# Attention with one score product, queries on partitions, and P scaled on GpSimd and transposed on TensorE

**Profiler page.** One profiled execution on the slowest core, in us unless ns is written; L12 is line 12 of the kernel. 1 busy time (PEld: TensorE's weight loads), 2 busy tenths in 40 slices (PEclk: granted clock), 3 DMA queues, 4 the chain that ended last, 5 costly groups with the idle time before them and its releaser, 6 DMA issues.

```text
span 6564.4 us, 90104 instructions
## 1 busy us (share of the span) xinstructions
PE 6157.1 (94%) x28761; PEld 4512.7 (69%) x28762; DVE 3220.5 (49%) x5122; ACT 2006.3 (31%) x3112; POOL 1682.1 (26%) x1104
## 2 busy tenths in 40 slices
PE   7988888888888799879999999999999999999998
PEld 6877333333333388768888888888888888888887
DVE  4423777777777577642223333333333333334555
ACT  2221444444444344311112232322222222222110
POOL 0012455555555533332210000000000000001222
PEclk9999788888888899889999999999999999999999
DMA  3344222222222233346333444443334333334555
GB/s 138 132 159 124 70 57 49 57 57 56 53 53 57 74 131 130 115 133 201 110 121 135 138 150 142 144 146 137 134 134 137 137 134 134 137 113 164 211 206 195
DMA packets 317222, 804.77 MB, mean 123 GB/s; under 512 B 70817, under 2 KB 108865, under 8 KB 316385
## 3 DMA queue, kind: packets, MB, share of 16 engines
q1 hardware_dynamic: 193632, 387.27, 19.1%
q0 software_dynamic: 65776, 223.12, 10.3%
q10 hardware_dynamic: 57744, 193.49, 7.6%
HBM read 596.49 MB, written 231.37 MB: 126 GB/s over the span
## 4 chain that ended last, share of the span: by engine, by line
PE 57%; DVE 0%; issue 0%; ACT 0%; POOL 0%; DVEq 0%; POOLq 0%
PE e_gu L113 12%; PE e_gu L115 12%; PE e_gu L114 12%; PE e_y_ps L115 6%; PE e_y_ps L113 6%; PE e_y_ps L114 6%; PE e_xt_ps L1611 3%; PE e_at_ps L1649 1%; DVE e_y_out L1573 0%; DVE e_y_out L1564 0%; DVE e_xt_lo L128 0%; DVE e_at_lo L128 0%; DVE e_act L1583 0%; ACT e_act L1511 0%; ACT e_xt_hi L1480 0%
## 5 line engine op out<-in xcount | busy, mean ns | idle before, releaser
L626 ACT ACTIVATE a_pt<-a_s,a_mbc 128x512 f32<-128x512 f32 x1024 | 648.7, 686 | 829.7 <-PE a_s L760 826.4
L1583 DVE TENSOR_TENSOR e_act<-e_act,e_gu 128x512 f32<-128x512 f32 x209 | 143.4, 686 | 1385.9 <-ACT e_act L1511 1385.9
L657 DVE CUSTOM_DVE_ANT_0 a_junk<-a_s,a_bias 128x512 bf16<-128x512 f32 x1024 | 670.0, 677 | 289.1 <-PE a_s L742 281.8
L742 PE MATMUL a_s<-a_ks,a_qs 96*128 96x512 f32 x1024 | 599.8, 603 | 222.0 <-DVE a_mx L657 190.1
L113 PE MATMUL e_y_ps<-e_w_hi,e_at_hi 128*128 128x512 f32 x1672 | 672.9, 402 | 7.3 <-DVE e_at_lo L128 7.3
L113 PE MATMUL e_gu<-e_w_hi,e_xt_hi 128*128 128x512 f32 x1712 | 677.5, 396 | 0.0
L115 PE MATMUL e_gu<-e_w_lo,e_xt_hi 128*128 128x512 f32 x1712 | 668.1, 390 | 0.0
L114 PE MATMUL e_gu<-e_w_hi,e_xt_lo 128*128 128x512 f32 x1712 | 666.5, 389 | 0.0
L115 PE MATMUL e_y_ps<-e_w_lo,e_at_hi 128*128 128x512 f32 x1672 | 655.4, 392 | 0.0
L114 PE MATMUL e_y_ps<-e_w_hi,e_at_lo 128*128 128x512 f32 x1672 | 650.8, 389 | 0.0
L113 PE MATMUL e_gu<-opening_w_hi,e_xt_hi 128*128 128x512 f32 x1632 | 646.6, 396 | 1.9 <-DVE e_xt_lo L128 1.9
(11 more groups left out here) (223 smaller groups left out, 11213.2 us busy)
## 6 DMA issues: line engine op xcount, KB each, us to landing
opening_raw<-in_w SPq DMA_DIRECT2D x408, 512.0 KB, 4.5
y_rows<-e_y_out ACTq DMA_DIRECT2D x145, 512.0 KB, 2.7
a_qs<-q_parts SPq DMA_DIRECT2D x192, 256.0 KB, 4.9
q_parts<-q_q_out POOLq DMA_DIRECT2D x64, 512.0 KB, 2.9
opening_x<-h_rows POOLq DMA_DIRECT2D x64, 512.0 KB
e_base<-base_rows ACTq DMA_DIRECT2D x64, 512.0 KB, 6.4
y_rows<-h_rows SPq DMA_DIRECT2D x48, 512.0 KB, 4.3
q_x_in<-in_x SPq DMA_DIRECT2D x32, 512.0 KB, 3.5
```

The costliest lines, as they stand in the source:

```text
L626: done = nc.scalar.activation(pt[:, kt, 2 * (g % 2) + v, :], s2[g % 2][:, v, :], ACT.Exp, bias=mbc[:, batch, kt:kt + 1], scale=SCALE)
L657: nc.vector.tensor_tensor_reduce(out=junk[:, n % 2, :], in0=s1[n % 2][:, :], in1=bias[:, n % ST, :], scale=1.0, scalar=-3.0e38, op0=ALU.ad ...
L742: nc.tensor.matmul(s1[n % 2][:, :], qs[slot][0:D3, n // ST, qt * P:(qt + 1) * P], ks[slot][0:D3, :], start=True, stop=True).then_inc(s1_re ...
L1583: nc.vector.tensor_tensor(act_sb[:, :], act_sb[:, :], gu[:, 1, :], ALU.mult).then_inc(act_ready, 1)
```

**Old kernel.**

- time, median of 3 (lowest to highest): 6558.78 us (6555.44 to 6560.46)
- the profiled execution: span: 6564.4 us
- attention's own matmuls, first and last start: 645.9 us and 2224.5 us
- busy over the whole span: PE, DVE, ACT, POOL: 94%, 49%, 31%, 26%
- L657 DVE mask and maximum, 128x512: 1024 times, mean 677 ns, and 81 ns to read the accumulator
- L626 ACT exponential, 128x512: 1024 times, mean 686 ns
- L673 DVE reciprocal, 128x128, four in a step: 66 in 400 us of attention, 946 ns each
- L682 DVE scaling of the output, 128x512: 17 in the same 400 us, 4081 ns each
- L1561 DVE copy from PSUM, 128x512 (experts): 145 times, mean 692 ns
- L956 ACT cast from PSUM, 128x1024 (output projection): 32 times, mean 1014 ns

**Computes.**

```python
# x, ctx: 8 x 512 x 1024 f32; 32 heads of 32 columns in 8 groups, 4 heads share one group's K and V
q = X @ Wq.T + bq                 # -> b, group, r, query, 32
k = encoder_output @ Wk.T + bk    # -> b, group, key, 32
v = encoder_output @ Wv.T + bv
scores = jnp.einsum('bgrqd,bgkd->bgrqk', q, k) / jnp.sqrt(jnp.float32(HD))
scores = jnp.where(causal_mask[None, None, None, :, :], -jnp.inf, scores)
scores = jnp.where(padding_mask[:, None, None, None, :], -jnp.inf, scores)
w = jax.nn.softmax(scores, axis=-1)
out = jnp.einsum('bgrqk,bgkd->bgrqd', w, v)
...
x = x + jnp.tanh(g_xattn[0]) * (out @ Wo.T + bo)
x = x + jnp.tanh(g_ffn[0]) * ffn(layernorm(x))   # RMS norm, 32 experts, top 4, and a shared expert
```

**Patch.** Scores are computed once, with queries on partitions. VectorE's one pass over a score tile adds the mask, scales it by -32^-0.5, writes it to SBUF (`sm`) and gives the least value of each query; ScalarE takes the exponential in place and sums each row; VectorE inverts the four sums of a head; GpSimd scales the head's P in place (`normalise`, four tensor_scalar of 128x512); TensorE transposes it in 16 blocks of 128x128 into PSUM (`tp`); ScalarE and VectorE copy one half each to `pt`; the product with V is as before, one step later. The unit of order is now a head ("item"): scores run three items ahead of the transposes, exponentials two, the scaling one. The second scores, the mask's matmul, the maxima's transpose, rows and transfers, the sums by GpSimd and by ones, and the scaling of the output are gone. The low part of the output weights moves from VectorE to GpSimd. Lines taken out are those of `attention` above and are not repeated.

```diff
...
+        sm = [t.sb(f"sm{s}", [P, ST, SEQ], F32) for s in range(RING)]
+        least = t.sb("least", [P, RING, ST], F32)
+        rsum = t.sb("rsum", [P, RING, ST], F32)
+        total = t.sb("total", [P, RING, ST], F32)
+        pt = [t.sb(f"pt{s}", [P, ST, HPG, SEQ], F32) for s in range(2)]
+        w_raw = t.sb("w_raw", [P, DM], F32)
...
+        tp = [t.ps(f"tp{s}", [P, 2, SEQ]) for s in range(2)]
+        pv = [t.ps(f"pv{s}", [P, SEQ]) for s in range(2)]
...
+                def normalise(i, r):
+                    pool.wait_ge(r_ready, i * HPG + (r + 1))
+                    carry(pool, ticks)
+                    for n in range(ST):
+                        nc.gpsimd.tensor_scalar(sm[r][:, n, :], sm[r][:, n, :], rsum[:, r, n:n + 1], 1.0, ALU.mult,
+                                                ALU.mult).then_inc(p_norm, 1)
...
                 def step(i, quarter, slot):
+                    for r in range(HPG):
+                        k, head = item(i, r, 1)
+                        if within(k, STEPS):
+                            normalise(k, head)
+                        if slot == RING - 1 and r == 0 and within(i + 1, STEPS):
+                            row_of_batch((quarter + 1) // 2, quarter * 2 + 4)
+                            for n in range(ST):
+                                pool.wait_ge(s1_least, i * NQ + (NQ - ST + n + 1))
+                                addend(n)
+                    for c in chunks(i):
+                        pool.wait_ge(w_hi, c + 1)
+                        nc.gpsimd.tensor_tensor(w[1][:, c, :], w_raw[:, :], w[0][:, c, :].bitcast(F32), ALU.subtract)\
+                            .then_inc(w_lo, 1)
                 in_fours(pool, STEPS, step)
...
+                def exponentials(i, r, n):
+                    act.wait_ge(s1_least, i * NQ + (r * ST + n + 1))
+                    carry(act, ticks)
+                    nc.scalar.activation(sm[r][:, n, :], sm[r][:, n, :], ACT.Exp, bias=least[:, r, n:n + 1], scale=-1.0,
+                                         accum_out=total[:, r, n:n + 1]).then_inc(p_exp, 1)
+                def left_keys(i, r, slot):
+                    act.wait_ge(tp_ready, i * (2 * HPG) + (2 * r + 1))
+                    after(act, pv_ready, (i - 1) * ST)
+                    carry(act, ticks)
+                    nc.scalar.copy(pt[slot % 2][:, 0:2, r, :], tp[0][:, :, :]).then_inc(pt_left, 1)
...
+                    for r in range(HPG):
+                        k, head = item(i, r, 2)
+                        for n in range(ST):
+                            if n == 2:
+                                left_keys(i, r, slot)
+                            if within(k, STEPS):
+                                exponentials(k, head, n)
...
+                def masked(i, r, n):
+                    dve.wait_ge(s1_ready, i * NQ + (r * ST + n + 1))
+                    if n == 0:
+                        after(dve, tp_ready, (i - 1) * (2 * HPG) + (2 * r + 2))
                     carry(dve, ticks)
+                    nc.vector.tensor_tensor_reduce(out=sm[r][:, n, :], in0=s1[n % 2][:, :], in1=bias[:, n, :],
+                                                   scale=-SCALE, scalar=3.0e38, op0=ALU.add, op1=ALU.min,
+                                                   accum_out=least[:, r, n:n + 1]).then_inc(s1_least, 1)
+                def invert(i, r):
+                    dve.wait_ge(p_exp, i * NQ + (r * ST + ST))
+                    nc.vector.reciprocal(rsum[:, r, :], total[:, r, :]).then_inc(r_ready, 1)
+                def right_keys(i, r, slot):
+                    dve.wait_ge(tp_ready, i * (2 * HPG) + (2 * r + 2))
+                    after(dve, pv_ready, (i - 1) * ST)
                     carry(dve, ticks)
+                    nc.vector.tensor_copy(pt[slot % 2][:, 2:4, r, :], tp[1][:, :, :]).then_inc(pt_right, 1)
+                def values_out(i, half, slot):
+                    dve.wait_ge(pv_ready, i * ST + ST)
+                    after(dve, o_stored[slot % 2], half * 16)
                     carry(dve, ticks)
+                    nc.vector.tensor_copy(o_out[:, slot % 2, :], pv[slot % 2][:, :]).then_inc(pv_out, 1)
...
+                    for r in range(HPG):
+                        if r > 0:
+                            right_keys(i, r - 1, slot)
+                        elif within(i - 1, STEPS):
+                            right_keys(i - 1, HPG - 1, slot + 1)
+                        if r == 0 and within(i - 2, STEPS):
+                            values_out(i - 2, quarter * 2 + (slot - 2) // 2, slot)
+                        if slot == RING - 1 and r == 1 and within(i + 1, STEPS):
+                            dve.wait_ge(bias_ready, quarter * ST + 2 * ST)
+                        for n in range(ST):
+                            k, head = item(i, r, 3)
+                            if within(k, STEPS):
+                                masked(k, head, n)
+                            if n == 0:
+                                k, head = item(i, r, 1)
+                                if within(k, STEPS):
+                                    invert(k, head)
...
+                def scores(i, r, slot, n):
+                    after(pe, s1_least, i * NQ + (r * ST + n - 1))
+                    nc.tensor.matmul(s1[n % 2][:, :], qs[slot % 2][:, r, n * P:(n + 1) * P], ks[slot % 2][:, :],
                                      start=True, stop=True).then_inc(s1_ready, 1)
+                def transposes(i, r, kt):
+                    if kt == 0:
+                        pe.wait_ge(p_norm, i * NQ + (r * ST + ST))
+                        after(pe, pt_left, i * HPG + r)
+                    elif kt == 2:
+                        after(pe, pt_right, i * HPG + r)
+                    for n in range(ST):
+                        done = nc.tensor.transpose(tp[kt // 2][:, kt % 2, n * P:(n + 1) * P],
+                                                   sm[r][:, n, kt * P:(kt + 1) * P], ident[:, :])
+                    if kt % 2 == 1:
+                        done.then_inc(tp_ready, 1)
+                def values(i, quarter, slot, kt):
+                    pe.wait_ge(pt_left if kt < 2 else pt_right, i * HPG + HPG)
+                    if kt == 0:
+                        pe.wait_ge(v_in[slot % RING], quarter * 16 + 16)
+                        after(pe, pv_out, i - 1)
                     for r in range(HPG):
+                        done = nc.tensor.matmul(pv[slot % 2][r * HD:(r + 1) * HD, :], vs[slot % RING][:, kt, :],
+                                                pt[slot % 2][:, kt, r, :], start=kt == 0, stop=kt == ST - 1,
+                                                tile_position=(0, r * HD))
+                    done.then_inc(pv_ready, 1)
...
                 def step(i, quarter, slot):
+                    for r in range(HPG):
+                        k, head = item(i, r, 3)
+                        if r == 1 and within(i + 1, STEPS):
+                            pe.wait_ge(qk_in[(slot + 1) % 2], (quarter * 2 + (slot + 1) // 2) * 96 + 96)
+                        for n in range(ST):
+                            if within(k, STEPS):
+                                scores(k, head, slot if r == 0 else slot + 1, n)
+                            transposes(i, r, n)
+                        if within(i - 1, STEPS):
+                            values(i - 1, quarter + (slot - 1) // RING, slot - 1, r)
...
```

More of the change, by code:

```diff
@@ L445, in _, with attention @@
                 in_pairs(pe, BATCH, step)
-def attention(nc, q_parts, k_parts, v_rows, mask_s, mask_st, mask_b, mask_b_col, o_cols, wo_t, w):
+def attention(nc, q_parts, k_parts, v_rows, mask_s, mask_b, o_cols, wo_t, w):
     with ExitStack() as ctx:
@@ L460, in attention @@
         STEPS = BATCH * GROUPS
-        SLOTS4 = 4
+        RING = 4
         NQ = HPG * ST
-        GR = 2 * ST
-        D3, ROWS = 3 * HD, 3 * HD + 2
+        D3 = 3 * HD
         ident = t.sb("ident", [P, P], F32)
[L466 to L470, removed]
@@ L471, in attention @@
-        ms_raw = t.sb("ms_raw", [P, ST, SEQ], U8)
-        mst_raw = t.sb("mst_raw", [P, ST, SEQ], U8)
+        qs = [t.sb(f"qs{s}", [D3, HPG, SEQ], F32R) for s in range(2)]
+        ks = [t.sb(f"ks{s}", [D3, SEQ], F32R) for s in range(2)]
+        vs = [t.sb(f"vs{s}", [P, ST, HD], F32) for s in range(RING)]
         ms = t.sb("ms", [P, ST, SEQ], BF16)
-        mst = t.sb("mst", [P, ST, SEQ], BF16)
         mb_raw = t.sb("mb_raw", [P, BATCH, SEQ], U8)
-        mb = t.sb("mb", [P, BATCH, SEQ], BF16)
+        mb = t.sb("mb", [P, SEQ], BF16)
@@ L488, in attention @@
+        least = t.sb("least", [P, RING, ST], F32)
[3 more added lines that the diff above has]
+        w_raw = t.sb("w_raw", [P, DM], F32)
         o_out = t.sb("o_out", [P, 2, SEQ], F32)
+        ms_raw = o_out[:, :, :].rearrange("p o t -> p (o t)").bitcast(U8)
         s1 = [t.ps(f"s1_{s}", [P, SEQ]) for s in range(2)]
-        s2 = [t.ps(f"s2_{s}", [P, 2, SEQ]) for s in range(2)]
@@ L500, in attention @@
```

(125 more changed lines are left out.)

169 lines of the change are left out of this document (24 added, 145 removed).

**After the run.** Run time went down by 5.1%.

| | before | changed |
|---|---|---|
| median of 4 (lowest to highest) | 6558.15 us (6555.44 to 6560.46) | 6221.83 us (6220.16 to 6230.38) |
| the profiled execution: span | 6564.4 us | 6218.2 us |
| attention: first score matmul to last value product | 646.0 to 2224.5, 1578.5 us | 642.1 to 1897.1, 1255.0 us |
| a step inside attention, 1200 to 1600 us | 400 / (264/16) = 24.2 us | 400 / (334/16) = 19.2 us |

The ratio is 0.9491, 95% interval 0.9478 to 0.9505: 336 us less. Attention gives 323.5 us of the 346.2 by which the two profiled spans differ. Another 10.9 us lie between the last value product and the first matmul of the output projection (27.1 us before, 16.2 after), where the last additions, reciprocals and scaling of the output used to stand; the other stages agree within 9 us.

A forecast was written before the change was run, and what follows sets the result against it. A loop through GpSimd's scaling, TensorE's turn, score pass and inversion was to set the step at 21.6 us, 2.6 less than before; over 64 steps 166 us go, giving 6390 us, range 6220 to 6600.

The forecast's parts named there:

- if GpSimd scales one input faster than it adds two: Attention, faster case: a step falls to VectorE's and TensorE's 19 us, the kernel to 6230 us; no separate chance given.
- TensorE bounds it: Attention before the change: TensorE busy 87%, 21.1 us of a 24.2 us step, at a granted clock of 0.85.
- blocked scaling: VectorE's scaling in attention before the change, 4.1 us a step, counted among the work VectorE loses.
- TensorE after, 19.3 us: Attention step: second scores and mask matmul take away 11.0 us, 64 transposes add 9.2, so TensorE comes to 19.3.
- VectorE after, about 18 us: Attention step: loses reciprocals 3.8 and scaling 4.1, keeps mask passes 12.1, gains four copies at about 1.3 and one output copy.
- the open term: GpSimd's scaling in attention: at its addition rate a tile of 512 costs 1.14 us, a step 18.3.
- the strongest way to a slower kernel: GpSimd's scaling at 1.42 us a tile, 22.8 a step; if the clock also falls, a step takes 26, the kernel 6670.
- A loop of two heads in 10.8 us sets the end: Attention: scaling 4.6, TensorE's turn 4.8, next score pass 0.8, inversion and hand-overs 0.6; 21.6 us for a step.

**Why the kernel became faster, and where the prediction was right and wrong.**

**The cause.** Before, VectorE scaled the output of each step (a step is one batch and group) with an instruction that reads two SBUF tiles, while GpSimd ran additions of 128x2048 that take 4.6 us each. The scaling waited for the addition that was running: it took 4081 ns, ending 0.55 us after the addition in each of the 62 of 64 cases where one was running, and 688 ns when the additions were left out. Behind it stood the mask passes, which read the first scores (queries on partitions) and so free the two buffers that TensorE writes them to; TensorE stopped, and its granted clock in attention was 0.85. With nothing changed but each addition given as four of 128x512, the scaling took 799 ns, the clock rose to 1.00, a step fell from 24.2 to 18.5 us, and the kernel took 6217.34 us; the change as made took 6221.83. The change has no VectorE instruction left in the steps that reads two SBUF tiles: the mask pass reads one PSUM and one SBUF tile, the copies read PSUM. Taking VectorE's scaling and reciprocals out of the kernel before, additions and TensorE's work untouched, gave 283.9 us of attention; taking the mask's matmuls out, with the scaling left in, gave 80.1. No run put the hold back into the changed kernel, or took the second scores out of the kernel before with the hold left in, so how the change's own gain divides between the two is argued, not measured.

On the hold, the Trainium skill says as much in "SBUF — State Buffer", section "Who interferes with whom": a VectorE instruction with two SBUF inputs contends with a GpSimd instruction that reads SBUF, one with at most one SBUF input does not, outside the modes that use two ports. The trace agrees on both: 4081 against 688 ns for the scaling, and 676 ns for the mask pass with GpSimd's additions as without them.

**What the smaller work of TensorE gave, and where it went.** Attention took 1235.9 us with the old work and short additions, 1255.0 us with the new work. The sum hides two effects. Three steps of four take 16.9 us in the changed kernel, and 18.1 to 18.5 with the old work and short additions: less work does show. But the fourth, in which the mask is built, takes 24.4 to 25.8 us in the changed kernel, and 19.0 to 20.6 in the other.

**Direction and range: right, the range barely.** Forecast was 6390 us, 6220 to 6600, faster with a chance of 0.77; measured were 6221.83, 2 us inside the lower edge. Forecast gain 169 us, measured 336. The prediction named this end: if GpSimd scales one input faster than it adds two, a step falls to VectorE's and TensorE's 19 us, 6230. It does, and the mean step is 19.2, but as a mean of 16.9 and about 25; that it met 19 is in part luck.

**"TensorE bounds it", of the kernel before: wrong, and the step that halved the gain.** The prediction read 87% busy at a clock of 0.85 as 21.1 us of work a step, and let 11.0 us go and 9.2 come. The same matmuls need 18.3 us when VectorE does not stop them (98% busy at full clock with GpSimd's additions left out). So 5.9 us of the 24.2 were stall and low clock: 3.0 us idle before first scores (49.2 us in 16.5 steps), of which 0.3 are left without the additions, the rest matmuls that ran slower. The forecast named the "blocked scaling" of 4.1 us, but counted it as VectorE's busy time only, not as a stop for TensorE. It also did not subtract the products with ones, which go too (18.1 us busy in 400, 1.1 of a step).

**TensorE after, 19.3 us: too high.** Measured are 91% of 19.2, 17.5 us, and 16.6 in the three shorter steps of each four. The weight load of a transpose, by which it was priced, took its 0.143 us. The old clock of 0.85 was carried over; it is 0.96, and 1.00 in those steps.

**VectorE after, about 18 us: near.** 86% of 19.2 us are 16.4, since the read of an accumulator starts about 0.07 us before its pass ends, and other instructions overlap likewise. A copy of 128x1024 took 1220 ns where 1.3 us were forecast.

**GpSimd, the open term: mis-sized.** Forecast were 1.14 us for a tile of 512 columns, by the rate of a two-input addition, with 1.42 us as the strongest way to a slower kernel; the one-input scaling takes 692 ns, 11.1 us a step instead of 18.3. The Trainium skill, "GPSIMD Engine Reference", section "Elementwise — side-by-side cycle accounting", gives 4497 ns for a two-input add of 2048 columns and puts the two-input rate at 2.6 cycles an element, against 1.03 for bodies of at most two operations. The trace agrees on the add, 4563 ns, and on the ratio of the rates: the scaling takes 692 ns at 512 columns and 294 at 32, which is 0.83 ns a column, the add 4563 ns at 2048 and about 1280 at 512, which is 2.14 (estimates from these pairs). The tensor_scalar of 128x1024 at 2848 ns has one operation where the scaling has two, and took 2850 ns in the changed kernel too, behind 1024 scalings of 692; it was no price for them, and why it is so dear is not shown.

**"A loop of two heads in 10.8 us sets the end": the loop is there, but it does not set the pace.** The timeline of the changed kernel shows it (GpSimd's scalings, TensorE's transposes, score and mask pass behind them):

```profile
...
1402.73 2.69 POOL L556 TENSOR_SCALAR a_sm<-a_sm,a_rsum 128x512 f32<-128x512 f32 x4 [1.52 <-DVE a_rsum L639]
...
1405.55 0.65 PE L703 MATMUL a_tp<-a_ident,a_sm 128*128 128x128 f32 x4
...
1409.25 0.50 PE L692 MATMUL a_s<-a_ks,a_qs 96*128 96x512 f32 x1
...
1410.42 0.68 DVE L633 CUSTOM_DVE_ANT_0 a_sm<-a_s,a_bias 128x512 f32<-128x512 f32 x1
...
1411.03 0.17 DVE L639 RECIPROCAL a_rsum<-a_total 128x4 f32<-128x4 f32 x1
...
1411.40 2.69 POOL L556 TENSOR_SCALAR a_sm<-a_sm,a_rsum 128x512 f32<-128x512 f32 x4 [1.97 <-DVE a_rsum L639]
...
```

The scaling ends at 1405.42, the transposes start at 1405.55, the next score at 1409.25, its mask pass at 1410.42, the inversion at 1411.03, and the scaling two heads on at 1411.40. That is 8.7 us for two heads, not 10.8. The scaling measured 2.7 where 4.6 stood, TensorE's turn 4.2 (1405.55 to 1409.75) where 4.8 stood; the way from there to the next scaling took 1.7 where 1.4 stood, part of it VectorE's copies. In the three shorter steps of each four TensorE is busy 98% and VectorE 96%. With GpSimd's scaling cut to 32 columns they became only 0.4 us shorter, and with each score matmul issued twice 2.5 us longer: the work of TensorE and VectorE sets their pace, not GpSimd's scaling.

**What the prediction did not have: the building of the mask.** It has no term for it. The kernel adds the two masks into one tile every four steps (a batch has eight, so every second time it rebuilds what is there). The change moved this addition from VectorE to GpSimd, between two scalings, and GpSimd may overwrite the one tile only behind the last mask passes that read it:

```profile
...
1432.63 4.48 POOL L550 TENSOR_TENSOR a_bias<-a_ms,a_mb 128x512 bf16<-128x512 bf16 x4 [0.27 <-POOL a_mb L545]
...
1437.44 0.69 DVE L633 CUSTOM_DVE_ANT_0 a_sm<-a_s,a_bias 128x512 f32<-128x512 f32 x1 [6.17 <-POOL a_bias L550]
...
1438.19 0.80 PE L692 MATMUL a_s<-a_ks,a_qs 96*128 96x512 f32 x1 [5.74 <-DVE a_least L633]
...
```

```profile
...
DVE a_sm L633 <- POOL a_bias L550: 109.1, 16, 14.7
...
```

VectorE waits 6.17 us, TensorE 5.74, and the score matmul behind it takes 0.80 us where 0.50 is usual: from 1438 to 1442 us the granted clock is 0.50. All such waits are 109.1 us, 1.7 us a step on average, and the steps they fall in take 7.5 to 8.9 us more than the others. No run took this wait away, so what it costs is not shown; an estimate from those steps is 8 us for each of 15, some 120 us.

**What to carry to other kernels.**

A busy share is not work: before counting what an engine saves, look whether its clock is below full and whether it stands still at a fixed place of each step. A mean step is not a step: list the starts of one instruction that comes once in each, and look at the long ones by themselves (16.9 and 25.4 us here, behind a mean of 19.2). If an instruction of VectorE takes several times what its shape takes elsewhere (4081 against 688 ns here), find what runs on GpSimd beside it; shorter GpSimd instructions gave here what the rewrite gave, and the mask pass, with one operand from PSUM, kept its 676 ns. For GpSimd, price one-input and two-input operations apart, and take the price from the same form of the instruction.

**What the runs showed of the hardware that was not expected.**

- VectorE's instruction with two SBUF inputs ended 0.55 us after the GpSimd addition that ran when it started, whether it had then taken 2.90 or 4.09 us. With the additions cut into pieces of 128x512 and GpSimd 84% busy it took 799 ns (691 to 869 over all steps), since the piece before it had 0.25 us left when it started.
- GpSimd pays too, in one piece of a step: the piece that started during the scaling took about 1.73 us, where a piece takes 1.28 us in the median. Of itself a piece costs more than a quarter of a whole addition, which is 1.17 us (4666 / 4).
- VectorE's mask addition of 128x2048 in bf16 took 3097 ns beside the whole additions, 1888 beside the pieces and 1226 without either. Without VectorE's scaling and reciprocals it began 0.3 us after a whole addition had, and took 5294.
- Less work on TensorE alone lowered its clock: without the mask's matmuls it was granted 0.81 instead of 0.85.
